# One graph layer over a dense adjacency matrix: a loader with one packet an engine and a normalisation on other engines

## The chip, the cores and the metric

The kernel runs on one core of a Trainium2 chip. The metric is the device time in microseconds of one execution, as the median of three runs. A core has TensorE (PE), VectorE (DVE), ScalarE (ACT), GpSimd (POOL) and SyncE (SP), and 16 DMA engines that move data between the chip's memory and the core's on-chip memory.

## The reference, cut to what matters

```python
# x: (8192, 64), adj: (8192, 8192), W: (64, 64), b: (64,), all float32
h = x @ W
y = x + adj @ h + b
out = (y - mean(y)) / sqrt(var(y) + 1e-5)      # over the last axis
```

adj alone is 268.4 MB and every element of it is used once.

## The kernel before, in words

The 8192 rows of adj are 64 tiles of 128 rows (4 MB each); four tiles are a block of 512 output rows. A ring of five slots (`ring`) holds tiles as they come in. The last slot first holds x.

- **GpSimd** issues all loads of adj. A tile is four loads (parts, 1 MB each). A part is 32 whole rows: partition 32a + r gets quarter a (2048 columns, 8 KB) of row r, by an indirect transfer with an index tile `quarter` that GpSimd builds at the start (L356). A tile's loads wait until TensorE has finished the tile that had the slot (L370); tile 4 waits for x to be transposed (L373). The last two tiles come in narrower lots of 512 columns a quarter (`piece`, L385), 32 loads.
- **VectorE** turns each part in place in 32x32 blocks (`turn`, L294) as soon as that part has landed, so that columns of adj come to lie on partitions.
- **TensorE** first transposes x (L170) and makes h = xW (L180), which stays on the chip. Then, for each tile, 64 products of a chunk of h with a turned chunk of adj add up in `acc` (L189), and two small ones add x (L198). It waits for all four turned parts of a tile.
- **ScalarE** takes `acc` out, adding the bias, into `sum_t` (L158). After each block TensorE turns `sum_t` back into rows (`to_rows`, L206, in the middle of the next block's first tile).
- **Normalising a block:** VectorE makes statistics, copies the rows to `y` and makes the moments (L262 to L268, after the turns of the next block's second tile). GpSimd adds eps, raises to -0.5, centres and scales (`normalise`, L344), queued among its own issues after tile 4b + 11; for block 13 and 14 that is behind the last tile's loads. SyncE stores the block. `row_stats` of a block waits until GpSimd has centred the one before (L259).
- **The last block** is normalised tile by tile (`tile_stats`, `tile_scale`): VectorE centres and scales, GpSimd makes the root (L395, L398).

The engines run their own instruction streams and wait for one another only through the semaphores that the code names. Loads, stores and instruction fetches share the 16 DMA engines in separate queues.

Of the kernel before, what the change touches and what calls it, by code (L numbers as in the profile page):

```python
# [5 lines left out]
def gnn_residual_layernorm(nc: bass.Bass, x: bass.AP, adj: bass.AP, w: bass.AP, bias: bass.AP, out: bass.AP):  # L6
# [8 lines left out]

    fp32 = mybir.dt.float32
    uint32 = mybir.dt.uint32
# [3 lines left out]
    P = 128  # L21
# [10 lines left out]
    WIDTH = 512  # L32
    LOTS = QUAD // WIDTH
    CPL = WIDTH // SQ
    RING = 5
    XP = N // P
# [5 lines left out]
    LATE = 2  # L42
    END = TILES - LATE
    assert XP == 2 * SQ and CHUNKS == XP and SPT * QUAD >= XP * F and LOTS == SPT

    ctx = ExitStack()
    with ctx:
# [13 lines left out]
        quarter = sb("quarter", [P, TILES * SPT], uint32)  # L61
        piece = sb("piece", [P, LATE * LOTS * SPT], uint32)
# [6 lines left out]
        y = sb("y", [P, TPB, F])  # L69
        centred = sb("centred", [P, TPB, F])  # L70
        normed = sb("normed", [P, 2, TPB, F])
        stats = sb("stats", [P, TPB, 6])
        moments = sb("moments", [P, TPB, 2])
        var_eps = sb("var_eps", [P, TPB])
        rstd = sb("rstd", [P, TPB])
        eps = sb("eps", [P, TPB])
        minus_half = sb("minus_half", [P, TPB])

# [3 lines left out]
        h_ps = [pb(f"h_ps{g}", [P, GROUP * 2 * F]) for g in range(2)]  # L82

# [4 lines left out]
        index_ready = sem("index_ready")  # L88
        part_landed = [[sem(f"part_landed{i}_{s}") for s in range(SPT)] for i in range(RING)]
        lot_landed = [[sem(f"lot_landed{i}_{k}") for k in range(LOTS)] for i in range(LATE)]  # L90
# [11 lines left out]
        y_ready = sem("y_ready")  # L102
# [3 lines left out]
        centred_ready = sem("centred_ready")  # L106
        normed_ready = sem("normed_ready")
        last_stored = sem("last_stored")
        stored = [sem(f"stored{i}") for i in range(2)]

        adj_quarters = adj.rearrange("n (a w) -> (n a) w", a=NQ)
        adj_pieces = adj.rearrange("n (a w) -> (n a) w", a=NQ * LOTS)
        out_v = out.rearrange("(b p t) k -> b p t k", b=BLOCKS, t=TPB)
        out_tile = out.rearrange("(b t p) k -> b t p k", b=BLOCKS, t=TPB)[LAST]
        def lots(n):

            return ring[:, n % RING, :, :].rearrange("p s w -> p (s w)").rearrange(
                "p (k s w) -> p k s w", k=LOTS, s=SPT)

        block = ctx.enter_context(nc.Block())  # L120

        @block.sync
        def _(sp):
            sp.dma_start(x_sb, x.rearrange("(p m) k -> p m k", m=XP)).then_inc(x_landed, 16)
            for b in range(LAST):
                sp.wait_ge(normed_ready, b + 1)
                sp.dma_start(out_v[b], normed[:, b % 2, :, :]).then_inc(stored[b % 2], 16)
            for t in range(TPB):
                sp.wait_ge(normed_ready, LAST + t + 1)
                sp.dma_start(out_tile[t], normed[:, LAST % 2, t, :]).then_inc(last_stored, 16)  # L130
            sp.wait_ge(stored[0], BLOCKS // 2 * 16)
            sp.wait_ge(stored[1], (BLOCKS // 2 - 1) * 16)
            sp.wait_ge(last_stored, TPB * 16)

        @block.scalar
        def _(act):
# [11 lines left out]
            for g in range(GROUPS):  # L148
                act.wait_ge(h_done, g + 1)
                nc.scalar.copy(h[:, g * 2 * GROUP:(g + 1) * 2 * GROUP, :].rearrange("p c f -> p (c f)"),  # L150
                               h_ps[g % 2][:, :]).then_inc(h_ready, 1)
            act.wait_ge(bias_landed, 16)
            for n in range(TILES):
                b, t = divmod(n, TPB)
                act.wait_ge(tile_done, n + 1)
                if t == 0 and b >= 2:
                    act.wait_ge(rows_ready, b - 1)
                nc.scalar.activation(sum_t[:, b % 2, t * P:(t + 1) * P], acc[n % 2][:, 0:P], ACT.Identity,  # L158
                                     bias=bias_col[:, 0:1]).then_inc(sum_left, 1)

        @block.tensor
        def _(pe):
# [29 lines left out]
            def add_x(n):  # L192


                a, v = divmod(n * VPT, SQ)
                for e in range(2):
                    at = acc[n % 2][e * F:(e + 1) * F, 0:P].rearrange("k (v e r) -> k e v r", e=2, r=SQ)[:, e]
                    nc.tensor.matmul(at, ident[:, e * F:(e + 1) * F], x_t[:, v:v + VPT, a, :],  # L198
                                     start=False, stop=False)

            def to_rows(b):
                pe.wait_ge(sum_left, (b + 1) * TPB)
                if b >= 2:
                    pe.wait_ge(y_ready, b - 1)
# [6 lines left out]
            def tile_to_rows(t):  # L211
                pe.wait_ge(sum_left, LAST * TPB + t + 1)
                pe.wait_ge(y_ready, LAST + t - 1)
                nc.tensor.matmul(rows_ps[(LAST + t) % 2][:, t, :], sum_t[:, LAST % 2, t * P:(t + 1) * P],
                                 fold[:, :], start=True, stop=True).then_inc(rows_ready, 1)

            for n in range(TILES):
# [5 lines left out]
                for chunk in range(CHUNKS):  # L223
                    k, c = divmod(chunk, CPL)
                    if n < END:
                        rows = ring[:, n % RING, :, chunk * SQ:(chunk + 1) * SQ]
                    else:

                        if c == 0:
                            pe.wait_ge(lot_turned, (n - END) * LOTS + k + 1)  # L230
                        elif n == TILES - 1 and k == LOTS - 1 and c == CPL // 2:
                            pe.wait_ge(lot_turned, LATE * LOTS + 1)
                        rows = lots(n)[:, k, :, c * SQ:(c + 1) * SQ]
                    last = multiply(n, chunk, rows)
                    if chunk == 1:
                        add_x(n)
                    elif chunk == CHUNKS // 2 and t == 0 and b > 0:
                        to_rows(b - 1)
                    elif chunk == CPL and b == LAST and t > 0:
                        tile_to_rows(t - 1)  # L240
                last.then_inc(tile_done, 1)
            tile_to_rows(TPB - 1)

        def centre(eng, b):
            eng.tensor_tensor(centred[:, :, :], y[:, :, :], moments[:, :, 0:1].to_broadcast([P, TPB, F]),  # L245
                              ALU.subtract).then_inc(centred_ready, 1)

        def scale(eng, b):
            eng.wait_ge(centred_ready, b + 1)
            eng.wait_ge(rstd_ready, b + 1)  # L250
            eng.tensor_tensor(normed[:, b % 2, :, :], centred[:, :, :],  # L251
                              rstd[:, :].rearrange("p (t a) -> p t a", a=1).to_broadcast([P, TPB, F]),
                              ALU.mult).then_inc(normed_ready, 1)

        @block.vector
        def _(dve):
            def row_stats(b):
                if b > 0:
                    dve.wait_ge(centred_ready, b)  # L259
                dve.wait_ge(rows_ready, b + 1)  # L260
                for t in range(TPB):
                    nc.vector.bn_stats(stats[:, t, :], rows_ps[b % 2][:, t, :])  # L262
                nc.vector.tensor_copy(y[:, :, :], rows_ps[b % 2][:, :, :]).then_inc(y_ready, 1)  # L263

            def row_moments(b):
                dve.drain()  # L266
# [4 lines left out]
            def tile_stats(t):  # L271
                i = (LAST + t) % 2
                if t == 0:

                    dve.wait_ge(normed_ready, LAST)
                dve.wait_ge(rows_ready, LAST + t + 1)
                nc.vector.bn_stats(stats[:, t, :], rows_ps[i][:, t, :])
                nc.vector.tensor_copy(y[:, t, :], rows_ps[i][:, t, :]).then_inc(y_ready, 1)
                dve.drain()
                nc.vector.bn_aggr(moments[:, t, :], stats[:, t, :]).then_inc(moments_ready, 1)  # L280
                dve.wait_ge(moments_ready, LAST + t + 1)
                nc.vector.tensor_scalar(centred[:, t, :], y[:, t, :], moments[:, t, 0:1], None,
                                        ALU.subtract).then_inc(centred_ready, 1)

            def tile_scale(t):
# [139 lines left out]
```

## Time and profile before

| | |
|---|---|
| median of three runs | 689.2 us (689.07 to 689.25) |
| the profiled execution | 688.43 us, of which the span from the first to the last instruction is 686.6 us |
| busy share of the span | PE 81%, DVE 88%, ACT 5%, POOL 45% |
| transfers | 273.86 MB, mean 399 GB/s; the software queue's packets take 94.4% of 16 engines |
| granted TensorE clock, mean | 0.944 of full speed |

The profile is one execution. Busy shares are means over the whole span, which here has a start (x, h), a long middle in which tiles follow one another, and an end. In the order of time a row gives the start and the length in microseconds, the engine, the line and the operation, and in brackets the idle time of the engine before it with what released it. In a queue's row stand its packets, megabytes and the time that its packets took as a share of 16 engines.

### The profile page before, as it was taken

Reading aid. Unit: us, or ns where it says so; the run is one execution under the profiler, and the core shown is the slowest. Engines: PE = TensorE matmul, PEld = TensorE weight load, DVE = VectorE, ACT = ScalarE, POOL = GpSimd, SP = SyncE. Lnnn points to the kernel's source line nnn. Section 1 sums busy time; section 2 is a strip of 40 time slices with the busy share of each in tenths; the row PEclk is TensorE's granted clock in tenths of the full one; section 3 lists DMA queues with packets and bytes.
Section 4 is the critical chain, followed back from the end, with each engine's and each line's share of the span. In section 5 each row is a group of like instructions: output and inputs, shape, how many; then the busy total and the mean of one; then the engine's idle time right before and its main releaser. Section 6 shows DMA issues by size and latency. Waiting matters only on the chain.

```text
span 686.6 us, 18630 instructions
## 1 busy us (share of the span) xinstructions
PE 556.2 (81%) x8768; PEld 538.3 (78%) x8768; DVE 606.8 (88%) x412; ACT 35.6 (5%) x105; POOL 308.2 (45%) x373
## 2 busy tenths in 40 slices
PE   4987888788797878879788778879879797876974
PEld 4886888788797877879778778869779787776963
DVE  2899998989899898989999899999999899999584
ACT  3300000000000000000000000000000000000000
POOL 7644344344525335443434534343452532547731
PEclk9999999999999999999999999999999999999998
DMA  8999999999999999999999999999999999999930
GB/s 316 424 420 421 421 418 422 419 419 422 419 419 422 420 421 421 418 420 420 420 421 420 421 420 421 421 421 421 419 419 420 421 420 419 421 421 413 364 147 6
DMA packets 41468, 273.86 MB, mean 399 GB/s; under 512 B 5552, under 2 KB 7472, under 8 KB 9520
## 3 DMA queue, kind: packets, MB, share of 16 engines
q0 software_dynamic: 38272, 268.45, 94.4%
q1 hardware_dynamic: 2880, 4.20, 1.7%
q8 instruction: 68, 1.11, 0.7%
q10 hardware_dynamic: 240, 0.03, 0.0%
q14 instruction: 8, 0.07, 0.0%
HBM read 270.57 MB, written 2.10 MB: 397 GB/s over the span
## 4 chain that ended last, share of the span: by engine, by line
DMA 57%; PE 14%; POOL 12%; DVE 10%; issue 5%; DVEq 1%; POOLq 0%; ACT 0%
DMA ring<-in_adj_dram,quarter 57%; PE acc L189 13%; DVE ring L294 9%; POOL ring L377 7%; POOL ring L385 4%; PE rows_ps L206 1%; DVEq L266 1%; DVE stats L262 0%; DVE moments L268 0%; PE acc L198 0%; POOL quarter L356 0%; POOL piece L362 0%; DVE y L263 0%; POOL rstd L342 0%; POOL centred L245 0%
## 5 line engine op out<-in xcount | busy, mean ns | idle before, releaser
L294 DVE STREAM_TRANSPOSE ring<-ring 128x2048 f32<-128x2048 f32 (+1 forms) x257 | 586.2, 2294 | 59.9 <-DMA ring<-in_adj_dram,quarter 58.6
L189 PE MATMUL acc<-ring,h 128*64 128x128 f32 x8192 | 508.7, 285 | 110.7 <-DVE ring L294 108.9
L189 PEld LDWEIGHTS acc<-ring,h 128*64 128x64 f32 x8192 | 485.0, 144 | 124.3 <-issue 101.8
L377 POOL DMA_INDIRECT ring<-in_adj_dram,quarter x248 | 234.0, 943 | 334.1 <-PE acc L189 275.4
L158 ACT ACTIVATE sum_t<-acc,bias_col 128x128 f32<-128x128 f32 x64 | 23.5, 367 | 625.7 <-PE acc L189 625.7
L385 POOL DMA_INDIRECT ring<-in_adj_dram,piece x32 | 30.3, 946 | 12.7 <-issue 9.4
L206 PE MATMUL rows_ps<-fold,sum_t 128*128 128x64 f32 x120 | 31.2, 403 | 0.0
L206 PEld LDWEIGHTS rows_ps<-fold,sum_t 128*128 128x128 f32 x120 | 29.1, 327 | 2.6 <-issue 2.6
L198 PE MATMUL acc<-x_t,ident 128*64 128x64 f32 x256 | 22.5, 233 | 0.0
L198 PEld LDWEIGHTS acc<-x_t,ident 128*64 128x64 f32 x256 | 20.7, 147 | 0.0
L170 PE MATMUL acc<-ident,ring 128*64 128x128 f32 x128 | 9.6, 313 | 8.8 <-DMA ring<-in_x_dram 8.8
L262 DVE BATCH_NORM_STATS2 stats<-rows_ps 128x6 f32<-128x64 f32 x60 | 8.8, 205 | 8.7 <-POOL centred L245 8.7
L342 POOL TENSOR_TENSOR rstd<-var_eps,minus_half 128x4 f32<-128x4 f32 x15 | 15.7, 1046 | 1.2
L170 PEld LDWEIGHTS acc<-ident,ring 128*64 128x64 f32 x128 | 8.6, 161 | 9.5 <-issue 8.8
L251 POOL TENSOR_TENSOR normed<-centred,rstd 128x256 f32<-128x256 f32 x15 | 9.2, 613 | 1.9
L245 POOL TENSOR_TENSOR centred<-y,moments 128x256 f32<-128x256 f32 x15 | 9.1, 606 | 0.0
L395 POOL TENSOR_TENSOR var_eps<-moments,eps 128x1 f32<-128x1 f32 x4 | 0.8, 189 | 17.5 <-DVE moments L280 17.5
L180 PE MATMUL h_ps<-w,x_t 128*128 128x128 f32 x64 | 7.5, 278 | 1.0 <-ACT x_t L144 1.0
L180 PEld LDWEIGHTS h_ps<-w,x_t 128*128 128x128 f32 x64 | 7.4, 191 | 1.2 <-issue 1.2
L268 DVE BATCH_NORM_AGGREGATE moments<-stats 128x2 f32<-128x6 f32 x60 | 5.7, 157 | 1.4
L144 ACT COPY x_t<-acc 128x128 f32<-128x128 f32 x32 | 6.2, 280 | 8.8 <-PE acc L170 8.4
L263 DVE COPY y<-rows_ps 128x256 f32<-128x256 f32 x15 | 6.0, 400 | 0.0
(26 smaller groups left out, 23.2 us busy)
## 6 DMA issues: line engine op xcount, KB each, us to landing
ring<-in_adj_dram,quarter POOLq DMA_INDIRECT x248, 33.7
ring<-in_x_dram SPq DMA_DIRECT2D x1, 2048.0 KB, 7.9
out_dram<-normed SPq DMA_DIRECT2D x15, 128.0 KB, 7.1
ring<-in_adj_dram,piece POOLq DMA_INDIRECT x32, 16.5
out_dram<-normed SPq DMA_DIRECT2D x4, 32.0 KB, 1.8
w<-in_L_gnn_W_dram ACTq DMA_DIRECT2D x2, 16.0 KB, 7.4
bias_col<-in_L_gnn_b_dram ACTq DMA_DIRECT2D x1, 0.2 KB, 6.9
```

What stands on the lines that cost most here:

```text
L158: nc.scalar.activation(sum_t[:, b % 2, t * P:(t + 1) * P], acc[n % 2][:, 0:P], ACT.Identity, bias=bias_col[:, 0:1]).then_inc(sum_left, 1)
L170: last = nc.tensor.matmul(xt_ps[g % 2][e * F:(e + 1) * F, n * P:(n + 1) * P], x_sb[:, e * SQ + g * GROUP + n, :], ident[:, :], start=True, ...
L180: last = nc.tensor.matmul(h_ps[g % 2][:, n * 2 * F:(n + 1) * 2 * F], x_t[:, g * GROUP + n, :, :].rearrange("k a r -> k (a r)"), w2[:, :, : ...
L189: return nc.tensor.matmul(acc[n % 2][e * F:(e + 1) * F, 0:P], h[:, chunk, :], rows, start=(chunk < 2), stop=(chunk >= CHUNKS - 2))
L198: nc.tensor.matmul(at, ident[:, e * F:(e + 1) * F], x_t[:, v:v + VPT, a, :], start=False, stop=False)
L206: last = nc.tensor.matmul(rows_ps[b % 2][:, t, :], sum_t[:, b % 2, :].rearrange("m (p t) -> m t p", t=TPB)[:, t, :], fold[:, :], start=Tru ...
L245: eng.tensor_tensor(centred[:, :, :], y[:, :, :], moments[:, :, 0:1].to_broadcast([P, TPB, F]), ALU.subtract).then_inc(centred_ready, 1)
L251: eng.tensor_tensor(normed[:, b % 2, :, :], centred[:, :, :], rstd[:, :].rearrange("p (t a) -> p t a", a=1).to_broadcast([P, TPB, F]), ALU ...
L294: return nc.vector.transpose(at, at)
L342: pool.tensor_tensor(rstd[:, :], var_eps[:, :], minus_half[:, :], ALU.pow).then_inc(rstd_ready, 1)
L377: pool.indirect_dma_start(ring[:, n % RING, s, :], None, adj_quarters, bass.IndirectOffsetOnAxis(ap=quarter[:, j:j + 1], axis=0),).then_in ...
L385: pool.indirect_dma_start(lots(n)[:, k, s, :], None, adj_pieces, bass.IndirectOffsetOnAxis(ap=piece[:, j:j + 1], axis=0),).then_inc(lot_la ...
```

## The change

- adj is loaded by direct transfers that GpSimd issues, without index tiles. A load is one quadrant (32 partitions, 2048 columns) of a whole tile, 1 MB as before, and is waited for as such: VectorE turns a tile only when its four quadrants are in. A tile's rows are now eight groups of 16 rows that lie 32 rows apart; each group is four partitions of the quadrant with four rows each, and is asked for as a single packet on one engine. Tile 2m has the first 16 rows of each 32, tile 2m + 1 the others. The order of quadrants is 0, 2, 1, 3, and the first two loads stand ahead of all else on GpSimd.
- `add_x` and the eviction into `sum_t` permute accordingly; the eviction undoes the order of rows.
- Normalising a block: VectorE makes statistics and moments straight from PSUM (no copy `y`), GpSimd the root as before, VectorE a shift = -mean x rstd one tile later, and ScalarE four activations rows x rstd + shift out of PSUM. Block 13's root stands ahead of the last two tiles' loads.
- The last two tiles: lots of 1024, 1024 columns, and 512, 512, 512, 256, 256; turns of 1024 columns. In the last block the rows of each tile have a PSUM tile of their own. GpSimd makes the root for the first two of its tiles, VectorE for the other two, by a shifted-integer guess and three Newton steps. Centring and scaling are one instruction.

```diff
+            def load_part(n, a):
+                pool.dma_start(ring[a * SQ:(a + 1) * SQ, n % RING, :, :], adj_v[n // 2, n % 2, a],
+                               single_packet=True).then_inc(part_landed[n % RING][a], 16)
+
+            load_part(0, QUADRANTS[0])
+            load_part(0, QUADRANTS[1])
             pool.memset(w2[:, :, :], 0.0).then_inc(rest_zeroed, 1)
...
-                    for s in range(SPT):
-                        j = n * SPT + s
-                        pool.indirect_dma_start(
-                            ring[:, n % RING, s, :], None, adj_quarters,
-                            bass.IndirectOffsetOnAxis(ap=quarter[:, j:j + 1], axis=0),
-                        ).then_inc(part_landed[n % RING][s], 16)
...
+                for a in QUADRANTS[2:] if n == 0 else QUADRANTS:
+                    load_part(n, a)
...
+            for n in LOTS:
+                pool.wait_ge(tile_done, n - RING + 1)
+                if n == END:
+                    block_rstd(LAST - 2)
+                for k, at, width, lot in lots(n):
+                    for a in QUADRANTS:
+                        pool.dma_start(lot[a * SQ:(a + 1) * SQ], adj_v[n // 2, n % 2, a][:, :, at:at + width],
+                                       single_packet=True).then_inc(lot_landed[n, k][a], 16)
+            block_rstd(LAST - 1)
...
+    LOTS = {TILES - 2: (1024, 1024), TILES - 1: (512, 512, 512, 256, 256)}
+        adj_v = adj.rearrange("(m g o u) (a w) -> m o a g u w", g=G, o=2, u=U, a=NQ)
...
+            def normalise(b):
+                act.wait_ge(shift_ready, b + 1)
+                if b >= 2:
+                    act.wait_ge(stored[b % 2], b // 2 * 16)
+                for t in range(TPB):
+                    last = nc.scalar.activation(normed[:, b % 2, t, :], rows_ps[b % 2][:, t, :], ACT.Identity,
+                                                bias=shift[:, b % 2, t:t + 1], scale=rstd[:, b % 2, t:t + 1])
+                last.then_inc(normed_ready, 1)
...
+                if t == 0 and b >= 2:
+                    normalise(b - 2)
+                elif t == 1 and b == LAST:
+                    normalise(LAST - 1)
...
+                for landed in part_landed[n % RING]:
+                    dve.wait_ge(landed, (n // RING + 1) * 16)
                 for s in range(SPT):
-                    dve.wait_ge(part_landed[n % RING][s], (n // RING + 1) * 16)
                     turn(ring[:, n % RING, s, :].rearrange("p (c r) -> p c r", r=SQ)).then_inc(part_turned, 1)
-                if t == 1 and b > 0:
+                if t == 0 and b >= 2:
+                    row_shift(b - 2)
+                elif t == 1 and b > 0:
                     row_stats(b - 1)
-                    row_moments(b - 1)
...
+            def tile_rstd(t):
+                dve.wait_ge(late_moments_ready, t + 1)
+                nc.vector.tensor_scalar(late_var[:, t:t + 1], late_moments[:, t, 1:2], EPS, None, ALU.add)
...
+                nc.vector.tensor_scalar(halved[:, :], late_var[:, t:t + 1].bitcast(int32), 1, None,
+                                        ALU.logical_shift_right).then_inc(root_ready, 1)
...
+                for i in range(STEPS):
+                    dve.wait_ge(root_ready, done + 2 + 2 * i)
+                    nc.vector.tensor_scalar(slope[:, :], root[i][:, :], root[i][:, 0:1], half_var[:, 0:1],
+                                            ALU.mult, ALU.mult).then_inc(root_ready, 1)
...
+            tile_rstd(2)
+            tile_apply(2)
+            tile_moments(3)
+            tile_rstd(3)
+            tile_apply(3)
```

## Rows read from the trace of the kernel before

**Rows 1.** Page, 40 equal slices: what the transfers moved, GB/s

```profile
GB/s 316 424 420 421 421 418 422 419 419 422 419 419 422 420 421 421 418 420 420 420 421 420 421 420 421 421 421 421 419 419 420 421 420 419 421 421 413 364 147 6
```

**Rows 2.** Transfer queues, 60 to 610 us: packets, MB, share; issues, us to landing

```profile
q0 software_dynamic: 31361, 228.37, 99.8%
q1 hardware_dynamic: 1872, 1.70, 0.9%
...
ring<-in_adj_dram,quarter POOLq DMA_INDIRECT x216, 33.9
```

**Rows 3.** Order of time, VectorE's turns: start, length, instruction; first and last of eight

```profile
36.66 2.31 DVE L294 STREAM_TRANSPOSE ring<-ring 128x2048 f32<-128x2048 f32 x1 [0.18 <-DMA ring<-in_adj_dram,quarter]
...
54.02 2.31 DVE L294 STREAM_TRANSPOSE ring<-ring 128x2048 f32<-128x2048 f32 x1 [0.17 <-DMA ring<-in_adj_dram,quarter]
```

**Rows 4.** Groups by line: busy us, mean ns of one, idle before

```profile
L294 DVE STREAM_TRANSPOSE ring<-ring 128x2048 f32<-128x2048 f32 x255 | 583.9, 2302 | 59.9 <-DMA ring<-in_adj_dram,quarter 58.6
...
L377 POOL DMA_INDIRECT ring<-in_adj_dram,quarter x248 | 234.0, 943 | 334.1 <-PE acc L189 275.4 <-issue 58.3 <-POOL piece L362 0.3
...
L158 ACT ACTIVATE sum_t<-acc,bias_col 128x128 f32<-128x128 f32 x64 | 23.5, 367 | 625.7 <-PE acc L189 625.7
...
L262 DVE BATCH_NORM_STATS2 stats<-rows_ps 128x6 f32<-128x64 f32 x60 | 8.8, 205 | 8.7 <-POOL centred L245 8.7
...
L263 DVE COPY y<-rows_ps 128x256 f32<-128x256 f32 x15 | 6.0, 400 | 0.0
L268 DVE BATCH_NORM_AGGREGATE moments<-stats 128x2 f32<-128x6 f32 x60 | 5.7, 157 | 1.4
```

**Rows 5.** Transfer queues, 4 to 6 us

```profile
q1 hardware_dynamic: 52, 0.85, 99.3%
```

**Rows 6.** Transfer queues, 646 to 652 us

```profile
DMA packets 581, 1.92 MB, mean 320 GB/s; under 512 B 116, under 2 KB 116, under 8 KB 580
...
q0 software_dynamic: 580, 1.90, 87.0%
```

**Rows 7.** Start of the run: transfers to 8.2 us, then instructions in order

```profile
DMA packets 380, 2.20 MB, mean 269 GB/s; under 512 B 243, under 2 KB 243, under 8 KB 243
...
8.79 9.57 PE L170 MATMUL acc<-ident,ring 128*64 128x128 f32 x128 [8.79 <-DMA ring<-in_x_dram]
...
27.52 0.44 PE L189 MATMUL acc<-ring,h 128*64 128x128 f32 x4 [0.68 <-ACT h L150]
...
34.96 0.37 ACT L158 ACTIVATE sum_t<-acc,bias_col 128x128 f32<-128x128 f32 x1 [7.49 <-PE acc L189]
```

**Rows 8.** Order of time, the end of the run

```profile
607.82 4.46 DVE L294 STREAM_TRANSPOSE ring<-ring 128x2048 f32<-128x2048 f32 x2
...
642.88 2.31 DVE L294 STREAM_TRANSPOSE ring<-ring 128x2048 f32<-128x2048 f32 x1 [0.52 <-DMA ring<-in_adj_dram,quarter]
...
653.86 0.62 DVE L262 BATCH_NORM_STATS2 stats<-rows_ps 128x6 f32<-128x64 f32 x4 [8.67 <-POOL centred L245]
...
672.54 2.36 DVE L294 STREAM_TRANSPOSE ring<-ring 128x1024 f32<-128x1024 f32 x2
...
677.20 0.23 DVE L277 BATCH_NORM_STATS2 stats<-rows_ps 128x6 f32<-128x64 f32 x1 [0.54 <-PE rows_ps L214]
...
677.64 0.18 DVE L280 BATCH_NORM_AGGREGATE moments<-stats 128x2 f32<-128x6 f32 x1
...
678.82 0.25 DVE L290 TENSOR_SCALAR normed<-centred,rstd 128x64 f32<-128x64 f32 x1 [0.68 <-POOL rstd L398]
679.10 0.33 SPq L130 DMA_DIRECT2D out_dram<-normed  x1
```

**Rows 9.** Page, transfer issues: count, KB each, median us to landing

```profile
ring<-in_x_dram SPq DMA_DIRECT2D x1, 2048.0 KB, 7.9
out_dram<-normed SPq DMA_DIRECT2D x15, 128.0 KB, 7.1
...
out_dram<-normed SPq DMA_DIRECT2D x4, 32.0 KB, 1.8
```

More of the change, by code:

```diff
@@ L41, in gnn_residual_layernorm @@
     LAST = BLOCKS - 1
-    LATE = 2
-    END = TILES - LATE
-    assert XP == 2 * SQ and CHUNKS == XP and SPT * QUAD >= XP * F and LOTS == SPT
+    LOTS = {TILES - 2: (1024, 1024), TILES - 1: (512, 512, 512, 256, 256)}
+    END = TILES - len(LOTS)
+    TURN = 1024
+    POOLED = 2
+    STEPS = 3
+    MAGIC = 0x5F3759DF - (1 << 31)
+    assert XP == 2 * SQ and CHUNKS == XP and SPT * QUAD >= XP * F
+    assert all(sum(widths) == QUAD for widths in LOTS.values())
     ctx = ExitStack()
@@ L222, in _ @@
                     pe.wait_ge(part_turned, (n + 1) * SPT)
[L223 to L240, printed above, removed]
+                    for chunk in range(CHUNKS):
+                        last = multiply(n, chunk, ring[:, n % RING, :, chunk * SQ:(chunk + 1) * SQ])
+                        if chunk == 1:
+                            add_x(n)
+                        elif chunk == CHUNKS // 2 and t == 0 and b > 0:
+                            to_rows(b - 1)
+                        elif chunk == CHUNKS // 4 and b == LAST and t > 0:
+                            tile_to_rows(t - 1)
+                else:
+                    for k, at, width, lot in lots(n):
+                        pe.wait_ge(lot_turned, lot_turns[n, k])
+                        for c in range(width // SQ):
+                            last = multiply(n, at // SQ + c, lot[:, :, c * SQ:(c + 1) * SQ])
+                            if k == 0 and c == 1:
+                                add_x(n)
+                            elif k == 0 and c == 8:
+                                tile_to_rows(t - 1)
@@ L390, in _ @@
-                if n >= 11 and (n - 11) % TPB == 0:
-                    normalise((n - 11) // TPB)
-            normalise(LAST - 1)
-            for t in range(TPB):
-                pool.wait_ge(moments_ready, LAST + t + 1)
-                pool.tensor_tensor(var_eps[:, t:t + 1], moments[:, t, 1:2], eps[:, t:t + 1],
+                for a in QUADRANTS[2:] if n == 0 else QUADRANTS:
+                    load_part(n, a)
+                if n >= 11 and (n - 11) % TPB == 0:
+                    block_rstd((n - 11) // TPB)
```

232 lines of the change are left out of this document (117 added, 115 removed).

## The prediction, made before the changed kernel ran

> **What bounds the kernel now.** I read the profile in four steps: the slices of the span, then the DMA queues in the long middle stretch, then the groups by line, then the order of time at both ends.
>
> The slices [rows 1] show the bound at once: from the second slice to the 36th the transfers move 418 to 424 GB/s, flat, and only the first slice and the last three or four fall away. The queue view of 60 to 610 us [rows 2] says what that is: the software queue, which carries adj, holds the 16 engines for 99.8% of the stretch, and a transfer lands 33.9 us after its issue, so more than three tiles of 4 MB stand in the queue. Nothing starves it. 228.37 MB in 550 us is 10.10 us a tile. In a stretch without stores the turns of one 1 MB part follow each other from 36.66 to 54.02 us, eight turns, seven distances of 2.48 us [rows 3]: 9.92 us a tile, or 310 ns for each of an engine's 32 packets of 8 KB. The rest of the 10.10 us is other queues' packets (q1's stores hold 0.9%).
>
> VectorE is next. It waits 58.6 us in all for landings [rows 4], and when data is there two turns take 4.46 us [rows 8], 2.23 each, so a tile costs 8.9 us and with a quarter of a block's statistics about 9.3, under 9.9. TensorE needs 7.4 us a tile (27.52 to 34.96 [rows 7]). So the middle is worth what the transfers' rate is worth, and nothing else; the ends must be looked at by themselves.
>
> **The transfers.** Before, a load is 128 rows of 8 KB, each a packet of its own: of the 31361 packets of q0 [rows 2], 228.37 MB / 8192 = 27877 are data, and the rest, 16 for each of some 216 loads, are the small writes that signal a landing. After, a load fills one quadrant with eight groups of 16 rows, and each group is one packet of 128 KB, so a tile is two data packets on each engine in place of 32. The bytes are the same. What can be saved is what a packet costs beyond its bytes. The x load gives it: its packets are 16 KB, and from 4 to 6 us 52 of them hold 99.3% of 16 engines [rows 5], 0.993 x 2 us x 16 / 52 = 611 ns. Two packets of 8 KB take 620. So a packet costs 9 ns and 8 KB of bytes 301 ns. If the 9 ns belong to the packet, 15 of 16 go: 32 x 8.4 ns = 0.27 us a tile, 16.7 us over the 62 full tiles. If they belong to the row that is copied, the gain is nothing. The nearest row that tells these apart is the tail's, where two rows of 2 KB share a packet of 4 KB: from 646 to 652 us [rows 6] 580 packets less 115 small ones are 465, 0.870 x 6 x 16 / 465 = 180 ns with the small writes, against 301 / 2 = 150 ns of bytes. That is 30 ns for two rows, so there a second row is not free; but those reads are short and the queue ran thin. I take 0.17 us a tile, a little above the middle because the long rows' own pair (611 and 620) is nearer to 8 KB rows than the 2 KB one: **62 x 0.17 = 10.5 us saved**, bounds 0 and 16.7.
>
> The Trainium skill speaks against this step: DMA: Bandwidth & Descriptors, section on why small descriptors are slow, gives a packet some three cycles and says that joining rows into packets is "only worth it at ≤256 B desc size". By its figure, three cycles of the 850 MHz that the page names, 3.5 ns, an estimate of the saving is 62 x 32 x 3.3 ns = 6.5 us, and the sum below would end 4 us later. The trace's 9 ns at 8 KB disagree with the size, not with the sign.
>
> **Waits that come with it.** VectorE now waits for all four quadrants and then turns four parts in a row, 8.9 us after the last landing in place of 2.3, so a ring slot comes free about 6.6 us later. What is late next is GpSimd's issue for that slot, and there 33.9 us of queue stand against it; 27 remain. Covered, at no cost; without the cover it would be 6.6 us a tile. GpSimd's price for a direct transfer is not in the trace; an indirect one takes 943 ns [rows 4] and the next follows 0.3 us later, SyncE's direct one 0.33 us [rows 8]. Up to 2.4 us a load it is hidden behind the transfers. The index builds go from the start.
>
> **Normalising.** The copy of y leaves VectorE (400 ns x 15 [rows 4]), a small product comes, both inside its idle time. GpSimd loses two 0.6 us operations a block and keeps the power. ScalarE gets four activations a block, at 367 ns for the nearest (a 128x128 eviction) at most 1.5 us; the eviction of the next tile stands behind them, and TensorE, 7.4 us from needing it, covers that. Worth nothing in the middle.
>
> **The start.** In the first 8.2 us 2.20 MB move at 269 GB/s [rows 7], which at 420 would be 5.2 us: 3 us stand empty, some of them the first answer's latency. The two loads put ahead of the memsets fill part of that. Bounds 0 and 3; I take 1.5 us saved. x now shares the engines with adj and lands later (first rival), without a cost up to a point.
>
> **The end.** Before, tile 61's last part is turned from 642.88; then VectorE stands 8.67 us in front of 653.86 [rows 8] because the statistics of block 14 wait for GpSimd's centring of block 13, which is queued behind 32 issues. So the span ends 43.7 us after 642.88. After, this stall goes, but the late turning takes its place. From the landing of tile 61 VectorE has four turns (8.9), block statistics (4 x 0.205 + 4 x 0.157 = 1.4 [rows 4]), sixteen narrow turns at 1.18 (two take 2.36 [rows 8]) = 18.9, three moments of 0.5 and two applications of 0.3: 31.3 us. The transfers of two tiles are through at 20, so VectorE is the bound here. Then the root of tile 2, nine dependent steps of 0.22 us (677.20 to 677.64 is two [rows 8]) and its application, 2.3; TensorE's last lot is done beside it; moments 0.5; root and application of tile 3, 2.3: 36.4. From the last normalisation's end at 679.07 to the end of the span is 7.5. Together 43.9, **0.2 us lost**; I allow 3 either way.
>
> **Sum.** 686.6 - 10.5 - 1.5 + 0.2 = 674.8 us of span. The profiled execution took 688.43, 1.8 more than its span, and the median of the three runs shown is 0.8 above that: 677.4, so **677 us** (-1.8%).
>
> **Rivals.**
>
> *x is starved (slower).* A queue's turn on an engine seems to be a packet: the 128 KB store, eight 1 KB packets on each engine, takes 7.1 us beside adj, while x, 16 times as large, takes 7.9 alone and a 32 KB store at the quiet end 1.8 [rows 9]. With adj packets of 128 KB, about 16 x 0.302 = 4.8 us each, x's eight packets and its signal could each wait for one. Then x would land with the four tiles of the free slots, at 2 + 5 + 4 x 9.75 = 46 us; transposes (9.57 us [rows 7]) delay the fifth tile to 56 and its data to 57.5; the first multiplication is 18.7 us after x (8.79 to 27.52), at 65, and frees slot 0 at 72; data again at 74, while tile 4 ends at 67. That is 11.5 + 7 = 18 us of empty engines: 695 us. It costs from the point where the first multiplication comes later than about 46 us, so x later than 27. Against it: the small signal writes are packets with turns of their own [rows 2], four a tile on each engine beside two data packets, so nine turns are 1.5 tiles, and x lands near 17 to 20. The Trainium skill, the same page, section on queues, rings and completion order, says that an engine drains a whole packet before it switches; that is this rival's mechanism, and the row of the store agrees with it.
>
> *No gain from packets.* The 9 ns stay with each row, as [rows 6] lean: 686.6 - 1.5 + 0.2 gives 688 in the median, within 0.2% of 689.2 (about what a measurement of this kernel can tell from no change) or just outside.
>
> *The rows' addresses collide (slower).* Eight groups lie 32 rows of 32 KB, 1 MB, apart and are read in step; before, 32 neighbouring rows were read whole. No row shows such reads. If the rate fell by 3%, 64 x 10.1 x 0.03 = 19 us without any packet gain: 707. The Trainium skill, same page, section on latency and other measured facts, has copies at a row pitch of 512 KiB at 207 of 214 GB/s, and 164 at 2 MiB; that no run here shows it keeps this rival small.
>
> *The end or GpSimd is worse.* Above 1.25 us an issue the last 28 lots come late, and each of nine root steps at 0.4 us adds 3 us to the end: 680 to 690.
>
> **How the numbers follow.** Forecast 0.53 (669 to 682); no packet gain 0.17 (684 to 690); x starved, wholly or partly, 0.15 (684 to 696); addresses 0.08 (over 692); end or GpSimd 0.07 (680 to 690). The range 668 to 694 leaves out the addresses, the wholly starved part and a tail under 668, about 0.19. Faster by over 0.2%, under 687.8: 0.53 + 0.07 of the second + 0.04 + 0.04 = 0.68. Within it 0.11: most of it the second case. Slower 0.21: 0.10 starved, 0.08 addresses, 0.03 the others.
>
> **What would show it.** Right: q0's data packets are about 1/16 as many; in the middle GB/s rises from 420 to about 427, and seven distances of tiles without stores shrink from 9.92 to about 9.75; VectorE turns four parts without a gap, then waits; x's first transposition starts before 27 us, and there is no empty slice ahead of 60 us; the last tile's root is a chain on VectorE of about 2 us, and VectorE has no wait of 8 us near the end but is busy to within 13 us of it. Wrong: 420 GB/s or less in the middle (packets, or addresses if below 415); engines idle between 45 and 75 us (x starved); VectorE waiting on ScalarE or GpSimd in the middle (the new normalising on the path).

## The result, and the profile after

The change made the kernel slower: 700.17 us in the median of four runs (699.55 to 700.96) against 689.13 us before on the same chip, a ratio of 1.0161 with a 95% interval of 1.0143 to 1.0178. The forecast was 677, the range 668 to 694. The profiled span is 697.7 us, 11.1 more than before.

The page first: the 40 slices of what the transfers moved, all packets, and adj's queue over the span, which answer to [rows 1, 2].

```profile
GB/s 345 408 411 408 409 408 406 410 409 410 409 407 410 406 411 408 408 410 409 409 409 408 408 408 409 408 410 408 408 410 410 408 406 409 408 409 408 387 250 14
DMA packets 75167, 274.04 MB, mean 393 GB/s; under 512 B 39248, under 2 KB 41168, under 8 KB 43216
...
q0 software_dynamic: 72000, 268.59, 96.4%
```

Before, over the span:

```profile
q0 software_dynamic: 38272, 268.45, 94.4%
```

From the second slice on it is 408 GB/s where it was 420. And q0, in which the forecast wanted a sixteenth of the data packets, has 72000 packets in place of 38272. Sorted by size, its records are 31744 of 8 KB and 2048 of 4 KB, exactly as before, and 38208 of 4 to 16 B, where before had 4480 of 4 B. So nothing was joined, and some 34000 small writes came in. The queues of the long middle, 60 to 610 us, beside [rows 2]:

```profile
q0 software_dynamic: 57601, 222.26, 100.8%
q1 hardware_dynamic: 1728, 1.57, 0.8%
...
ring<-in_adj_dram POOLq DMA_DIRECT2D x209, 1024.0 KB, 30.6
```

222.26 MB in 550 us is 10.38 us a tile, before 10.10: 0.28 us lost a tile, 17.2 us over 62 tiles. The loads still queue for 30.6 us, so nothing starves the engines: they are slower while full. By size again, in this stretch the 4 B packets hold 3.1% of 16 engines' time (0.4% before), 9.1 ns each, and the 8 KB packets 97.7% (99.4%), 317 ns each in place of 314. The shares add up to over 100%, so packets overlap a little, and they alone don't split the 0.28 us between small packets and longer large ones.

The order of time: VectorE's turns at the start, where [rows 3] stands for before, with four parts in one row; then TensorE's first transposition and first product [rows 7].

```profile
30.52 8.89 DVE L357 STREAM_TRANSPOSE ring<-ring 128x2048 f32<-128x2048 f32 x4 [1.84 <-DMA ring<-in_adj_dram]
...
61.35 4.51 DVE L357 STREAM_TRANSPOSE ring<-ring 128x2048 f32<-128x2048 f32 x2 [1.38 <-DMA ring<-in_adj_dram]
```

```profile
9.74 10.20 PE L221 MATMUL acc<-ident,ring 128*64 128x128 f32 x128 [9.74 <-DMA ring<-in_x_dram]
...
29.11 0.44 PE L240 MATMUL acc<-ring,h 128*64 128x128 f32 x4 [0.68 <-ACT h L182]
```

Three distances of tiles in 30.83 us are 10.28 each; VectorE turns four parts without a gap and then waits for landings, as it should if transfers bound it. x is transposed from 9.74, one microsecond later than before. The groups by line, which answer to [rows 4]:

```profile
L357 DVE STREAM_TRANSPOSE ring<-ring 128x2048 f32<-128x2048 f32 (+1 forms) x264 | 569.9, 2216 | 102.7 <-DMA ring<-in_adj_dram 102.7
...
L396 POOL DMA_DIRECT2D ring<-in_adj_dram x248 | 158.4, 645 | 452.0 <-PE acc L240 426.8 <-issue 17.6 <-PE acc L221 6.5
L205 ACT ACTIVATE sum_t<-acc,bias_col 128x128 f32<-128x128 f32 x64 | 31.9, 498 | 613.1 <-PE acc L240 613.1
...
L189 ACT ACTIVATE normed<-rows_ps,shift,rstd 128x64 f32<-128x64 f32 x60 | 19.1, 404 | 1.7 <-DVE shift L316 1.7
```

And the end, VectorE in order of time, beside [rows 8]:

```profile
658.56 8.89 DVE L357 STREAM_TRANSPOSE ring<-ring 128x2048 f32<-128x2048 f32 x4 [1.42 <-DMA ring<-in_adj_dram]
...
687.08 1.25 DVE L357 STREAM_TRANSPOSE ring<-ring 128x1024 f32<-128x1024 f32 x1
688.25 0.11 DVE L330 TENSOR_SCALAR late_var<-late_moments 128x1 f32<-128x1 f32 x1
...
692.24 0.23 DVE L321 BATCH_NORM_STATS2 late_stats<-late_ps 128x6 f32<-128x64 f32 x1 [1.39 <-PE late_ps L266]
...
695.02 0.35 DVE L353 TENSOR_SCALAR late_normed<-late_ps,late_moments,late_rstd 128x64 f32<-128x64 f32 x1
```

These rows split the 11.1 us. Tile 61 is turned from 658.56 in place of 642.88, 15.7 later: 17.2 lost in the middle, so about 1.5 won at the start. From there to the last normalisation's end it is 36.8 us (before 36.2): 0.6 lost. From that end to the end of the span it is 2.4 us in place of 7.5: 5.1 won, which no step had foreseen. The start's 1.5 is what the other terms leave over. Read by itself in the packets, adj's first one starts at 5.58 us in place of 8.02, and the first 4.19 MB, a tile, are in at 18.53 in place of 19.52: 1.0, or 1.3 with that tile's slower rate counted.

### The profile page after: what moved, and what is told of

Same layout as the page of the kernel before. It is cut to its first block, busy times and chain, and to the rows that moved or that the text cites. A ratio compares the mean times of both kernels' runs of the same rounds, so it can differ in the third digit from the quotient of the medians.

```text
span 697.7 us, 18780 instructions
## 1 busy us (share of the span) xinstructions
PE 557.9 (80%) x8768; PEld 540.2 (77%) x8768; DVE 590.0 (85%) x431; ACT 60.1 (9%) x165; POOL 198.0 (28%) x323
## 4 chain that ended last, share of the span: by engine, by line
DMA 58%; PE 21%; DVE 12%; issue 4%; POOL 3%; ACT 0%; DVEq 0%
DMA ring<-in_adj_dram 57%; PE acc L240 18%; DVE ring L357 12%; POOL ring L396 3%; PE acc L221 1%; DMA ring<-in_x_dram 1%; PE rows_ps L259 1%; PE acc L251 1%; ACT sum_t L205 0%; DVE slope L341 0%; PE late_ps L266 0%; PE h_ps L266 0%; DVEq L362 0%; DVE root L345 0%; DVE late_normed L353 0%
## 5 line engine op out<-in xcount | busy, mean ns | idle before, releaser
L357 DVE STREAM_TRANSPOSE ring<-ring 128x2048 f32<-128x2048 f32 (+1 forms) x264 | 569.9, 2216 | 102.7 <-DMA ring<-in_adj_dram 102.7
L396 POOL DMA_DIRECT2D ring<-in_adj_dram x248 | 158.4, 645 | 452.0 <-PE acc L240 426.8
L205 ACT ACTIVATE sum_t<-acc,bias_col 128x128 f32<-128x128 f32 x64 | 31.9, 498 | 613.1 <-PE acc L240 613.1
L251 PE MATMUL acc<-x_t,ident 128*64 128x64 f32 x256 | 28.7, 288 | 0.0
L189 ACT ACTIVATE normed<-rows_ps,shift,rstd 128x64 f32<-128x64 f32 x60 | 19.1, 404 | 1.7 <-DVE shift L316 1.7
L441 POOL DMA_DIRECT2D ring<-in_adj_dram x28 | 17.9, 649 | 3.2 <-PE acc L240 3.2
L221 PE MATMUL acc<-ident,ring 128*64 128x128 f32 x128 | 10.2, 332 | 9.7 <-DMA ring<-in_x_dram 9.7
L221 PEld LDWEIGHTS acc<-ident,ring 128*64 128x64 f32 x128 | 9.5, 173 | 10.2 <-issue 9.7
L417 POOL TENSOR_TENSOR var_eps<-moments,eps 128x4 f32<-128x4 f32 x15 | 3.2, 212 | 16.2 <-DVE moments L307 11.6
L182 ACT COPY h<-h_ps 128x512 f32<-128x512 f32 x8 | 4.7, 586 | 3.6 <-PE h_ps L231 3.6
L446 POOL TENSOR_TENSOR late_var<-late_moments,eps 128x1 f32<-128x1 f32 x2 | 0.4, 192 | 10.2 <-DVE late_moments L323 10.2
```

Of the source, the lines that this page charges most:

```text
L189: last = nc.scalar.activation(normed[:, b % 2, t, :], rows_ps[b % 2][:, t, :], ACT.Identity, bias=shift[:, b % 2, t:t + 1], scale=rstd[:, ...
L205: nc.scalar.activation(to, acc[n % 2][:, 0:P].rearrange("k (s g j) -> k s g j", s=SPT, g=G), ACT.Identity, bias=bias_col[:, 0:1]).then_inc ...
L221: last = nc.tensor.matmul(xt_ps[g % 2][e * F:(e + 1) * F, n * P:(n + 1) * P], x_sb[:, e * SQ + g * GROUP + n, :], ident[:, :], start=True, ...
L251: nc.tensor.matmul(at, ident[:, e * F:(e + 1) * F], rows, start=False, stop=False)
L357: return nc.vector.transpose(at, at)
L396: pool.dma_start(ring[a * SQ:(a + 1) * SQ, n % RING, :, :], adj_v[n // 2, n % 2, a], single_packet=True).then_inc(part_landed[n % RING][a] ...
```

## The experiments

The small packets can be counted out. q0 has 37184 of 4 B, 768 of 8 and 256 of 16; if the last two are two and four writes joined, these are 39744 writes, and there are 276 loads (248 of whole quadrants, 28 of lots): 144 each. Sixteen are the signals, which every load had before. The 128 others are 8 x 16: one for each of a group's sixteen rows, on each of the eight engines that eight groups leave without data. **The theory** after the result: these paddings, 4 x 128 / 16 = 32 a tile on each engine at 9 ns, are the loss. **The rivals:** the rows' addresses, the flag, or loads on eight engines by themselves.

**1. The same rows, loaded indirectly.** Places, order of rows and the whole-tile wait are the change's; only full tiles' loads are indirect again.

```diff
-                pool.dma_start(ring[a * SQ:(a + 1) * SQ, n % RING, :, :], adj_v[n // 2, n % 2, a],
-                               single_packet=True).then_inc(part_landed[n % RING][a], 16)
+                pool.indirect_dma_start(
+                    ring[:, n % RING, s, :], None, adj_quarters,
+                    bass.IndirectOffsetOnAxis(ap=quarter[:, j:j + 1], axis=0),
+                ).then_inc(part_landed[n % RING][s], 16)
```

> The changed kernel with the full tiles' loads issued as indirect transfers again, of the same rows of adj into the same places, and still waited for as a whole tile; all else as changed. Theory (each direct load of eight groups writes 16 padding packets of 4 bytes on each of the eight engines that have no group, 9 ns each, 0.29 us a tile): q0's packets under 512 B fall from 37184 to about 8000, the middle goes from 408 back to 420 GB/s, 62 x 0.287 = 17.8 us less, and 1 to 3 us more at the start for the index tiles: 683 to 685 us. Rival (the rows' addresses, groups 1 MB apart, slow the reads): the same addresses are read, the middle stays near 408 and the time near 700.

Measured: 685.83 us (685.74 to 686.89), ratio 0.9958 (0.9939 to 0.9976). The queues from 60 to 610 us:

```profile
DMA packets 33161, 230.99 MB, mean 420 GB/s; under 512 B 3679, under 2 KB 5215, under 8 KB 5215
...
q0 software_dynamic: 31370, 228.43, 99.8%
```

The rate of before, from the same rows at the same addresses and with the same wait for whole tiles: the addresses are out, and so is the wait. What was lost is in the direct loads. The time is 0.8 above the range expected; the index tiles cost more at the start, where adj's first packet starts at 10.36 us, 2.3 later than before.

**2. Without the flag.**

```diff
-                               single_packet=True).then_inc(part_landed[n % RING][a], 16)
+                               ).then_inc(part_landed[n % RING][a], 16)
```

> The changed kernel without the one-packet flag on its loads, all else the same. Theory (the flag does nothing for a load of 128 rows, as the profile shows 31744 packets of 8 KB with it, the number of before): the same packets and 700.2 us within 0.5. Rival (the flag does join rows and the profile only counts rows): without it the time rises by what joining saves, up to 16.7 us, 717, or falls if joining costs.

Measured: 700.08 us (699.38 to 700.8), ratio 1.016, and again 31744 packets of 8 KB among 72000. The flag does nothing to these loads, for good or ill.

**3. All late roots on GpSimd.**

```diff
-    POOLED = 2
+    POOLED = 4
```

> The changed kernel with the roots of all four last tiles on GpSimd, as before the change; VectorE's Newton chains go. Theory (GpSimd's closing instruction ends 7.6 us after its last operation, and in the changed kernel that is hidden because GpSimd finishes early): VectorE's last normalisation comes about 1.3 us earlier than 695.0, yet the span ends 7.6 us after GpSimd's last root at about 693.5, so 701 us of span and 703 to 704 us. Rival (the end is set by the last store's landing, 2.3 us after the last normalisation): 696.6 us of span, 698.5 to 699.

Measured: 699.72 us (699.48 to 700.74), span 697.6. The last root and the last normalisation:

```profile
692.90 0.54 POOL L447 TENSOR_TENSOR late_rstd<-late_var,minus_half 128x1 f32<-128x1 f32 x1
...
693.48 0.34 DVE L353 TENSOR_SCALAR late_normed<-late_ps,late_moments,late_rstd 128x64 f32<-128x64 f32 x1 [0.93 <-POOL late_rstd L447]
```

The arithmetic ended 1.5 us earlier, and the span not at all. The trace also holds a record of GpSimd's closing drain (DRAIN, its last instruction): from 692.86 it lasts 4.51 us, to 697.37, and ends the run. Before, it started at 678.14, lasted 8.18 us and ended at 686.32, 0.2 before the span's end. The time lies between the two that were expected, since the drain is real but shorter than 8 us here; run 11 repeats the test where it is long.

**4. Four groups of 32 rows.**

```diff
-    G = 8
+    G = 4
```

> The changed kernel with four groups of 32 neighbouring rows in place of eight groups of 16, so a load has data on four engines and twelve have none; the order of rows is adapted, all else the same. Theory (padding, 32 packets of 4 bytes on each engine without a group): 96 in place of 32 a tile and engine, 0.58 us more a tile, 36 us in all, 736 us, and about 105000 packets under 512 B on q0. Rival (addresses): the rows of a tile are whole neighbours again as before the change, so the middle recovers to 420 GB/s and the time falls to about 682.

Measured: 1209.91 us (1120.27 to 1236.9). Of its page:

```profile
DMA packets 41407, 273.89 MB, mean 222 GB/s; under 512 B 5488, under 2 KB 7408, under 8 KB 9456
...
q0 software_dynamic: 38208, 268.45, 98.0%
```

Both expectations missed. The four groups lie without a gap, 128 neighbouring rows. q0 has 4416 writes of 4 B, 16 for each of 276 loads: the padding is gone, as if the load went to all engines (which ones it used, the trace doesn't show), and so is about half the rate. From 60 to 610 us a packet of 8 KB took 590 ns here, 314 before. The four executions scatter by 10%, so only the halved rate is read from them; even the fastest, 1120 us, moved at most 245 GB/s in the mean.

**5. Small packets added to run 1.**

```diff
+                    if n > 0:
+                        act.wait_ge(dummy_landed, n * 16)
+                    act.dma_start(spare[:, 0:8:2], x.rearrange("(p m) k -> p m k", m=XP)[:, 0, 0:F:16]).then_inc(dummy_landed, 16)
```

> The kernel of the indirect rows (685.83 us, 420 GB/s in the middle) with one more thing: behind the eviction of each of the first 60 tiles ScalarE's queue loads 512 single elements of 4 B of x into a tile that nobody reads, 32 more packets of 4 B on each engine a tile, as many as the idle engines' small writes of the change. The outputs are the reference's. Theory (the 4 B packets are the loss, some 9 ns each on every engine): 60 x 32 x 9 ns = 17 us, so about 703 us (697 to 712, as a read of 4 B may cost more than such a write), and about 408 GB/s in the middle. Rival (direct transfers on eight engines of the sixteen are slow by themselves, whatever the small packets): the new packets are hidden or take their bytes alone, 685 to 689 us and 420 GB/s.

Measured: 756.76 us (754.13 to 758.02), far over both. The chain went through ScalarE, as its first wait shows:

```profile
ACT sum_t L213 <- DMA spare<-in_x_dram: 396.6, 33, 15.1
```

A load of 33 packets an engine lands up to 15 us after its issue, probably because between two of them the engine takes an 8 KB packet from the other queue; that is longer than a tile, and evictions stand behind it. From 60 to 180 us the queue was still full. Run 5 there, then run 1 in the same stretch:

```profile
q0 software_dynamic: 6745, 49.12, 99.1%
q10 hardware_dynamic: 4300, 0.02, 2.2%
```

```profile
q0 software_dynamic: 6858, 49.92, 100.0%
```

10.25 us a tile against 10.08, for 23 small packets an engine: 7 ns each. The 23 hold each load's signal too. The time of the run says nothing about the theory; this stretch does.

**6. The change without its loader.** Loads, parts and lots of before; normalising and end of the change.

```diff
-            def load_part(n, a):
+                for s in range(SPT):
+                    j = n * SPT + s
+                    pool.indirect_dma_start(
+                        ring[:, n % RING, s, :], None, adj_quarters,
...
-                for landed in part_landed[n % RING]:
-                    dve.wait_ge(landed, (n // RING + 1) * 16)
                 for s in range(SPT):
+                    dve.wait_ge(part_landed[n % RING][s], (n // RING + 1) * 16)
```

> The change without its loader: adj comes in as before (indirect transfers, parts of 8 KB rows turned one by one, lots of 512 for the last two tiles); normalising on VectorE and ScalarE, the last tiles' root on VectorE and their own PSUM as in the change. The outputs are the reference's. Theory (all of the loss is the small packets, and the end gained about 5 us because GpSimd's closing drain lies beside other work, while VectorE's stall of 8.7 us went): middle as before, 420 GB/s, tile 61 turned from about 643; no stall after it, about 5 us of drain off the path: span about 676, time about 677.5 us, ratio 0.983. Rival (the end's wait and drain only made room for the next late thing): 685 to 689 us, ratio 0.995 to 1.

Measured: 676.97 us (676.39 to 677.54), ratio 0.9818 (0.9799 to 0.9836): faster than both kernels. VectorE's last part of tile 61 and its last instruction:

```profile
642.75 2.31 DVE L346 STREAM_TRANSPOSE ring<-ring 128x2048 f32<-128x2048 f32 x1 [0.59 <-DMA ring<-in_adj_dram,quarter]
...
672.68 0.34 DVE L342 TENSOR_SCALAR late_normed<-late_ps,late_moments,late_rstd 128x64 f32<-128x64 f32 x1
```

Up to 642.75 it is the kernel before. From there to the last normalisation's end it takes 30.3 us in place of 36.2, and 1.9 to the span's end in place of 7.5: 5.9 from the stall that went and the other edits of the end together, 5.6 from the drain, which starts at 661.96 and lies beside other work. Against this run the loader costs 22.7 us of span: 15.8 up to tile 61 and 6.9 at the end, of which the turning of a whole tile behind its last landing, 8.9 us in place of 2.3, would be 6.6. Here the loader is all that differs: its packets, that wait, its order of rows, its lots and its start.

**7 and 9. Loads of 64 rows, in two orders.** Each load takes every other partition of a quadrant. Run 7 issues both halves of a quadrant in a row, run 9 first halves of all quadrants, then second halves.

```diff
+                for q in range(2):
+                    pool.dma_start(ring[a * SQ + q:(a + 1) * SQ:2, n % RING, :, :], adj_half[n // 2, n % 2, a, q],
+                                   single_packet=True).then_inc(part_landed[n % RING][a], 16)
```

```diff
+                for q in range(2):
+                    for a in QUADRANTS:
+                        load_part(n, a, q)
```

> The change with eight loads of 64 rows a tile in place of four of 128: each takes every other partition of a quadrant, eight groups of eight rows, with the one-packet flag; within the groups rows land in the wrong order, so the sums are of other rows. Theory A (the flag joins rows only in loads of up to 64 rows): q0 has packets of 64 KB and one small packet in place of eight on each idle engine; the 0.29 us a tile of small packets falls to about 0.1 and the fixed cost of the long ones goes, 672 to 685 us. Theory B (the flag joins nothing here): 31744 packets of 8 KB again, the same 32 small writes a tile on each engine and four more signals, 4 x 9 ns x 62 = 2 us more than the change: about 702 us.

> The loads of 64 rows again (1095 us), in another order: the first halves of all four quadrants, then the second halves, so that two loads in a row go to different quadrants on different engines, as in the change. The rows still land in the wrong order. Theory (in the run before, both halves of the engines wrote one quadrant at a time, and one quadrant takes half the rate): about 400 GB/s again; 31744 packets of 8 KB, 32 small writes a tile and engine and four more signals: 700 to 706 us. Rival (loads of 64 rows, or of every other partition, are slow by themselves): above 950 us.

Measured: run 7 took 1095.29 us (1012.54 to 1261.86), run 9 700.64 us (699.47 to 701.5; ratio 1.0172, 1.0154 to 1.019). Of each the slices from 60 to 610 us, run 7 first:

```profile
GB/s 207 212 211 218 223 221 222 219 212 216 211 222 213 212 216 213 217 220 215 222 235 243 264 265 281 258 269 246 268 285 312 334 328 330 275 277 299 324 311 308
```

```profile
GB/s 410 408 408 408 407 411 401 412 409 408 408 411 408 408 410 408 408 411 407 408 410 408 408 410 408 409 410 407 409 409 408 409 411 408 409 410 408 408 410 407
...
q0 software_dynamic: 60996, 222.18, 100.9%
```

Run 7 missed, and run 9 holds the reason: the same loads in an order in which neighbours write different quadrants have the change's rate. Run 7's rate recovers late, which its order alone doesn't explain; it may be that the two halves of the engines drift apart. The Trainium skill, SBUF — State Buffer, section on Door 1, gives 32 partitions half of the memory's ports and about 218 GB/s; the 222 GB/s of run 4 and the 207 to 223 of run 7's first half agree. The Trainium skill, SBUF — State Buffer again, section on issuing two DMAs to hit both halves, says that only one transfer over all 128 partitions reaches every port. The change's 408 GB/s with loads of 32 partitions disagrees; that two such loads run at once on different engines is inferred from the padding.

In both runs q0 has 31744 packets of 8 KB: loads of 64 rows aren't joined either. In run 9 the four signals more a tile cost nothing that shows (222.18 MB against 222.26), where 2 us was expected: not every small packet costs its 9 ns, and why is open.

**8. The small elements on GpSimd's own queue.**

```diff
+                    pool.dma_start(spare[:, n, 0:8:2], x.rearrange("(p m) k -> p m k", m=XP)[:, 0, 0:F:16]).then_inc(dummy_landed, 16)
```

> The kernel of the indirect rows (685.83 us) again, with the 512 elements of 4 B a tile on GpSimd's own queue, behind the loads of each of the 62 full tiles, each into its own place, so that nobody waits for them before the end (behind ScalarE, in the run before, each waited for the one before it, and the evictions with it). Again 32 packets of 4 B on each engine a tile, now in the queue of the 8 KB packets, where the change has its own. The outputs are the reference's. Theory (the small packets are the loss, 9 ns each): 62 x 32 x 9 ns = 18 us, 704 us (700 to 712), middle at 403 to 409 GB/s without a stall. Rival (the eight-engine transfers are slow for another reason, and the run before was slow by its waits alone): 685 to 690 us, 418 to 420 GB/s.

Measured: 704.56 us (704.21 to 704.91), ratio 1.0224 (1.0206 to 1.0243). From 60 to 610 us:

```profile
q0 software_dynamic: 32209, 222.21, 100.0%
```

The number is the one expected, the way to it isn't: q0 has 32209 packets, not some 58000. The 32 elements of an engine went as one packet of 128 B, 41 ns long, and it is the 8 KB packets that grew, from 314 ns in the mean to 322. So 512 such elements cost 0.28 us a tile even when joined, but as a test of separate packets this run doesn't count.

**10. Sixteen separate packets a tile.** Run 5 with half the elements, so that a load should not outlast a tile.

```diff
-                        act.dma_start(spare[:, 0:8:2], x.rearrange("(p m) k -> p m k", m=XP)[:, 0, 0:F:16])
+                        act.dma_start(spare[:, 0:8:4], x.rearrange("(p m) k -> p m k", m=XP)[:, 0, 0:F:32])
```

> The first run with small packets again (ScalarE's queue, first 60 tiles), with 256 elements a tile in place of 512: 16 separate packets of 4 B on each engine. With 32 a load landed 14.7 us after its issue, longer than a tile, and ScalarE stood in front of it; half as many should land in about 7.5 us, under the tile's 10.1, so that nobody waits. The outputs are the reference's. Theory (a separate packet of 4 B costs every engine 8 to 9 ns): 60 x 16 x 8 to 9 ns = 7.7 to 8.6 us over the 685.83 of the indirect rows, 694 us (692.5 to 696), 414 to 415 GB/s in the middle. Rival (such packets are hidden in what the engines leave idle): 685 to 688 us, 420 GB/s.

Measured: 693.86 us (693.4 to 694.17), ratio 1.0063 (1.0046 to 1.0079). From 60 to 610 us:

```profile
q0 software_dynamic: 30962, 225.48, 98.8%
q10 hardware_dynamic: 14440, 0.06, 1.6%
```

Now they are separate. A load lands 10.2 us after its issue in the median, where 7.5 was expected, so ScalarE still waits for some, 11.7 us at the longest; but the two queues hold 100.4% of the engines' time, so the transfers don't wait for it. The 14440 packets are 17 an engine for each of 53 loads, 16 elements and the load's signal. 8.0 us over run 1, 8.0 / (60 x 17) = 7.8 ns a packet. The change's 0.28 us / 32 is 8.7 ns. So the price of a small packet is measured here, and the count says that the paddings are such packets. At 7.8 ns they make 0.25 of the 0.28 us. No run loads on eight engines without padding; by this count, what such loads could cost by themselves is the other 0.03 us, 2 us in the kernel.

**11. Run 6 with all late roots on GpSimd.** The edit of run 3 on run 6.

> The change without its loader (676.97 us, span 675.0), with the reciprocal roots of the last two tiles on GpSimd as well, as tiles 0 and 1 have them. The outputs are the reference's. Theory (GpSimd closes with a drain of some 8.2 us, which ends the run if GpSimd works last): its last product starts near 670.9 and its drain ends near 679, span 679, time 681 us, though the last normalisation on VectorE comes about 1.5 us earlier. Rival (the drain costs nothing, the last store ends the run): span 673.5, time 675.5 us.

Measured: 680.68 us (680.48 to 681.07), span 679.3, 4.3 longer than run 6, although its last instructions come earlier:

```profile
670.90 0.54 POOL L451 TENSOR_TENSOR late_rstd<-late_var,minus_half 128x1 f32<-128x1 f32 x1
...
671.48 0.34 DVE L342 TENSOR_SCALAR late_normed<-late_ps,late_moments,late_rstd 128x64 f32<-128x64 f32 x1 [0.93 <-POOL late_rstd L451]
```

GpSimd's drain runs from 670.87 for 8.18 us to 679.05 and ends the run. That is the 7.5 us behind the last normalisation in the kernel before.

## Why the prediction was wrong, point by point

- **What bounds the kernel** held: transfers from the second slice to the end, and the loss is theirs.
- **The transfers** is the step that failed, in its second sentence: "each group is one packet of 128 KB, so a tile is two data packets on each engine in place of 32". No row of before showed a load with that flag; the sentence took the joining from the code's request, and no rival doubted it. The records show 31744 packets of 8 KB, as before; the flag is inert (run 2), so the 10.5 us were never there. The same step read the small writes as 16 signals a load and asked only what a packet fewer saves, not what eight idle engines are given to write: 32 small packets a tile, +17.2 us (runs 1 and 10). The term was -10.5 and measured +17.2. The 9 ns of a packet was near the right size: run 10 has 7.8 for one of 4 B. The Trainium skill's three cycles (DMA: Bandwidth & Descriptors, section on why small descriptors are slow), 3.5 ns by the estimate made above, stay under it.
- **Bounds and rivals:** the lower bound "nothing" was no bound, since a loss was left out. *No gain from packets* was half of what happened. *Addresses* had the right sign and a time 7 us off, and the sign set for it, a rate under 415 GB/s, came; run 1 refutes it all the same. *x starved* could not come, as there were no packets of 128 KB for x to wait for: x landed 8.9 us after issue (7.9). *The end or GpSimd* didn't come: 645 ns an issue, about 0.25 us a root step.
- **Waits that come with it:** the later slot stayed covered, 30.6 us of queue remain (27 forecast). A direct issue costs GpSimd 645 ns, hidden. The permuting eviction rose from 367 to 498 ns, hidden too.
- **Normalising:** worth nothing in the middle, as forecast (run 6 turns tile 61's last part from 642.75, before from 642.88); ScalarE's activations take 404 ns.
- **The start:** 1.5 us forecast; 1.5 as the difference of 17.2 and 15.7, and 1.0 to 1.3 read by itself.
- **The end:** to the last normalisation 36.8 us against 36.4 forecast; the root and its application take 2.6 us from 688.25 (2.3 forecast), VectorE waits 1.39 us for TensorE's last rows, which the forecast held covered, and the stall of 8.67 us is gone. But the last term, "from the last normalisation's end at 679.07 to the end of the span is 7.5", was carried over as if it were the store's. It was GpSimd's drain: 5.1 us won, unforeseen. With the old loader the last roots on VectorE hide a drain of 8.2 us, which is worth 4.3 us (run 11 against run 6). In the change itself they win nothing that shows (run 3 has a span of 697.6 against 697.7): the drain is only 4.5 us there, and VectorE's roots end 1.5 us later. With all roots on GpSimd run 3 ends 3.8 us after its last normalisation, where the kernel before took 7.5, so 3.7 of the 5.1 are the shorter drain.
- **Sum:** +17.2 - 1.5 + 0.6 - 5.1 = +11.2 us of span, measured 11.1; the start's term was fitted to the others, so this is no check of it. That run 6 lands on the forecast of 677 is chance: its gain is the end's alone.

## What to carry to other kernels

Count packets by size before and after a change of a loader: a transfer that uses half of the engines may still give the others something to write, and some 9 ns a small write cost 17 us where transfers are the bound. Loads of 32 partitions that follow one another should write different ones, or the rate can halve; this is shown for the order 0, 2, 1, 3 of quadrants against the same quadrant twice in a row (runs 9 and 7), and quadrant 0 followed by 1 was not run. At the end of a run, look at which engine closes last, and give the last work to one whose drain is short.

## What the runs showed of the hardware that was not expected

- A direct load by GpSimd over eight groups of 16 rows wrote 144 small packets, 128 more than its signals. The Trainium skill, DMA: Bandwidth & Descriptors, section on why a DMA increments its semaphore by 16, says that all 16 engines post the increment of such a load even when fewer carry its data; the 16 signals agree, and which engines carry the 128 is inferred here from their number.
- GpSimd's closing drain took 8.2 us before and in runs 6 and 11, but 4.52 after the change and 4.51 in run 3; in runs 1, 5 and 10 it took 7.87, in run 8 4.93 and in run 9 5.82. Why is open.
- A load of 33 small packets an engine beside a full queue took up to 15 us, 0.45 us a packet, and one of 17 took 10.2 us, 0.60 a packet (run 10); some 10 ns of that are the packet's own time.
